# A routed feed-forward kernel: last table parts by the age of the rows, a row buffer for each block of sums, and the closing sums under the last nine tiles

## What was changed

- The join in pieces: the VectorE chain for part 0 of the table, one piece until now, is cut in four and put between the evictions of the last diffusion body. `second_choice` and `place` are cut in two, and the subtraction for the low halves of the weights in four.
- Parts 1 and 2 of the table are ordered by the age of the rows: for each part the tiles whose rows all come from groups 0 to 5 stand first, then those with rows of group 6, then those with rows of group 7. Both are made in pieces between tiles 15 and 32, and the loop is written out up to tile 39.
- After result tile 55 all rows of blocks 0 to 5 are there (`OLD` was 63 and is 56), after tile 62 those of block 6 (`SIX`), after tile 70 those of block 7.
- Each of the 8 blocks has an SBUF buffer of its own for the rows that are read back (four buffers were used in turn). Block loads alternate with the last tile loads.
- The sums start in step 62 in place of step 68. The three that are left after the tiles use two PSUM banks in turn.

```diff
-FIRST_SUM = 68
+LOOP = 5 * UNROLL
+FIRST_SUM = 62
...
-OLD = (2 * TOKENS // NG * (NG - 2) - STARTS[1] * SLOT + E * (SLOT - 1)) // SLOT + STARTS[2]
+AGES = 3
+
+
+def tiles_of(groups):
+
+    return (groups * 2 * TOKENS // NG + E * (SLOT - 1)) // SLOT
+
+
+assert 2 * TOKENS // NG * (NG - 2) // SLOT <= STARTS[2]
+OLD = STARTS[2] + E
+SIX = tiles_of(NG - 1)
...
+        xr = sb("xr", [P, 2048], F32)
+        xn2 = xr[:, 0:1024].rearrange("p (q k d) -> p q k d", q=2, k=NC)
+        XR = xr[:, 1024:2048].bitcast(F16).rearrange("p (q h t n) -> p q h t n", q=2, h=2, t=NC)
+        ylast = sb("ylast", [P, 2048], F32)
...
-            return yin[n // 2 % len(yin)][:, n % 2 * OB // 2:(n % 2 + 1) * OB // 2]
+            return yin[n // 2][:, n % 2 * OB // 2:(n % 2 + 1) * OB // 2]
+
+        def spares(n):
+
+            return 1 if n <= NTILES - FIRST_SUM else 2
+
+        def sum_bank(n):
+
+            return ps[:, 3 - (n - NTILES + FIRST_SUM) % 2 if n >= NTILES - FIRST_SUM else 3, :].rearrange("p (i d) -> p i d", d=D)
 
         yin = [a.rearrange("p (i k d) -> p i k d", i=OB, k=2) for a in (
             z1w, uw, zb[:],
-            B[:, 2].rearrange("p a k n -> p (a k n)").bitcast(F32))]
+            B[:, 2].rearrange("p a k n -> p (a k n)").bitcast(F32), Vw[:], xx[:], xr[:], ylast[:])]
         assert at[0] <= 2 * 2 * NC * N
 
         ps = ctx.enter_context(nc.psum_tensor("ps", [P, 8, 512], F32))
         psT = ps[:, 0, :].bitcast(F16).rearrange("p (h n) -> p h n", h=2)
         psR = ps[:, 7, :]
+
+        def table_bank(part):
+
+            return psR[0:1, TAB:512] if part == 0 else ps[0:1, 3, :]
...
+            for t in range(WIDE, LOOP):
+                between(t)
+                step(t, t % UNROLL)
+            with eng.Fori(LOOP, end, UNROLL) as t0:
...
             def load_y(b):
-                if b >= len(yin):
-                    sp.wait_ge(s("combined"), 2 * (b - len(yin) + 1))
-                sp.dma_start(yin[b % len(yin)], ybuf[b * YB:(b + 1) * YB, :].rearrange("(p i k) d -> p i k d", i=OB, k=2)).then_inc(
-                    s(f"y_in{b % len(yin)}"), 16)
+                sp.dma_start(yin[b], ybuf[b * YB:(b + 1) * YB, :].rearrange("(p i k) d -> p i k d", i=OB, k=2)).then_inc(s(f"y_in{b}"), 16)
+
+            def results(tiles):
+                for n in range(NY):
+                    sp.wait_ge(s(f"put{n}"), 32 * ((tiles + NY - 1 - n) // NY))
 
             def store(b):
                 sp.wait_ge(s("combined"), 2 * (b + 1))
                 sp.dma_start(out_rows[:, b * OB:(b + 1) * OB, :], X[:, b * OB:(b + 1) * OB, :]).then_inc(s("out_st"), 16)
 
             load_tiles(STARTS[2], OLD + UNROLL)
-            for n in range(NY):
-                sp.wait_ge(s(f"put{n}"), 32 * ((OLD + NY - 1 - n) // NY))
-            for b in range(len(yin)):
-                load_y(b)
-            load_tiles(OLD + UNROLL, NTILES)
-            for b in range(len(yin), old_blocks):
-                load_y(b)
-            for b in range(old_blocks - 1):
-                store(b)
-            for n in range(NY):
-                sp.wait_ge(s(f"put{n}"), 32 * ((NTILES + NY - 1 - n) // NY))
-            for b in range(old_blocks, blocks):
-                load_y(b)
-            for b in range(old_blocks - 1, blocks):
+            results(OLD)
+            for n in range(NTILES - OLD - UNROLL):
+                load_tiles(OLD + UNROLL + n, OLD + UNROLL + n + 1)
+                if n < old_blocks:
+                    load_y(n)
+            results(SIX)
+            load_y(old_blocks)
+            store(0)
+            store(1)
+            results(NTILES)
+            load_y(old_blocks + 1)
+            for b in range(2, blocks):
                 store(b)
             sp.wait_ge(s("out_st"), 16 * blocks)
...
-            moves = [(q, k, half) for q in range(NP) for k in range(2) for half in range(2)]
+            moves = [(q, k, half) for k in range(2) for q in range(NP) for half in range(2)]
...
-            first_move = 11
+            first_move = 14
             for t in range(NTILES):
+                if t == 2:
+                    ln2_rstd(NG - 1, 1)
                 if t == 0:
                     group_moves(NG - 2, 0, 2)
                 elif t < 7:
                     group_moves(NG - 2, t + 1, t + 2)
-                if 1 <= t <= NP:
-                    ln2_rstd(NG - 1, t - 1)
+                if t == 1:
+                    ln2_rstd(NG - 1, 0)
                 if t == first_move:
                     route(NG - 1)
-                if t >= first_move and (t - first_move) % 3 == 0:
-                    n = (t - first_move) // 3
+                if t >= first_move and (t - first_move) % 2 == 0:
+                    n = (t - first_move) // 2
                     group_moves(NG - 1, n, n + 1)
                 put_tile(t)
...
-                if 2 <= t < 2 + NP:
-                    ln2_norm(NG - 1, t - 2)
-                    ln2_hi(NG - 1, t - 2)
-                if t == 5:
+                if 3 <= t < 3 + NP:
+                    ln2_norm(NG - 1, t - 3)
+                    ln2_hi(NG - 1, t - 3)
+                if t == 6:
                     rt_evac(NG - 1, 0)
                     rt_evac(NG - 1, 1)
-                if t == 7:
+                if t == 8:
                     expo(NG - 1)
...
             def sums(n):
-                act.wait_ge(s(f"y_in{n // 2 % len(yin)}"), 16 * (n // 2 // len(yin) + 1))
-                if n > 0:
-                    act.wait_ge(s("combined"), n)
-                copy(ps[:, 3, :].rearrange("p (i d) -> p i d", d=D), half(n)[:, :, 0, :]).then_inc(s("y_first"), 1)
+                act.wait_ge(s(f"y_in{n // 2}"), 16)
+                if n >= spares(n):
+                    act.wait_ge(s("combined"), n - spares(n) + 1)
+                if n >= NTILES - FIRST_SUM:
+                    act.wait_ge(s("h_parts"), NTILES)
+                copy(sum_bank(n), half(n)[:, :, 0, :]).then_inc(s("y_first"), 1)
...
+                if g == NG - 1:
+                    table_first()
                 v_lo(b1, 1, 0)
+                if g == NG - 1:
+                    table_shares(0)
                 next_lo(b1 + 1)
                 ln2_lo(h, 0)
                 v_lo(b1, 1, 1)
                 z_lo(b0, 0, (0, 1))
                 ln2_lo(h, 1)
-                z_lo(b0, 0, (2, 3))
+                z_lo(b0, 0, (2,))
+                if g == NG - 1:
+                    table_places(0)
+                z_lo(b0, 0, (3,))
                 bias_add(b1)
                 next_stats(b1 + 2)
+                if g == NG - 1:
+                    table_copy(0)
+                for c in range(NC - 1):
+                    z_lo(b1, 1, (c,))
+                    if g < 3:
+                        weights(g, c, NC)
+                first_choice(h)
+                z_lo(b1, 1, (NC - 1,))
                 if g < 3:
-                    weights(g)
-                if g == NG - 1:
-                    table_first()
-                z_lo(b1, 1, (0, 1, 2))
-                first_choice(h)
-                z_lo(b1, 1, (3,))
+                    weights(g, NC - 1, NC)
...
+            def ages_ends(part):
+
+                st = table_steps[part]
+                st.done(v.tensor_tensor(sizes[:], regs[:], first_row.unsqueeze(1).to_broadcast([P, AGES, E]), ALU.subtract))
+                v.tensor_copy(ends[:, 0], taken[:, 0:E])
+                st.wait()
+                st.done(v.tensor_scalar(sizei[:, 0], sizes[:], float(0 if part == 1 else SLOT - 1), None, ALU.add))
+                st.wait()
+                st.done(v.tensor_scalar(sizei[:, 1], sizei[:, 0], SLOT.bit_length() - 1, None, ALU.logical_shift_right))
+                st.wait()
+                st.done(v.tensor_copy(ends[:, 1:], sizei[:, 1]))
+                st.wait()
+                st.done(v.tensor_tensor(ends[:, 1:], ends[:, 1:], taken[:, 0:E].unsqueeze(1).to_broadcast([P, AGES, E]), ALU.max))
+                st.wait()
+
+            def ages_shares(part):
+
+                st = table_steps[part]
+                flat = lambda a: a.rearrange("p s e -> p (s e)")
+                v.tensor_copy(begin[:, 0:AGES * E], flat(ends[:, 0:AGES]))
+                st.done(v.tensor_tensor(sizes[:], ends[:, 1:], ends[:, 0:AGES], ALU.subtract))
+                st.wait()
+                st.done(v.tensor_tensor_scan(upto[:, 1:], k32[:, C_ONE:C_ONE + AGES * E], flat(sizes[:]), 0.0, ALU.mult, ALU.add))
+                st.wait()
+                if part == 1:
+                    st.done(v.tensor_scalar(upto[:, 1:], upto[:, 1:], float(STARTS[2] - STARTS[1]), None, ALU.min))
+                    st.wait()
+                    st.done(v.tensor_tensor(flat(sizes[:]), upto[:, 1:], upto[:, 0:AGES * E], ALU.subtract))
+                    st.wait()
+                v.tensor_scalar(jump[:, 0], upto[:, 1:], tile_no, None, ALU.is_le)
+                st.done(v.tensor_tensor(jump[:, 1], begin[:, 1:], begin[:, 0:AGES * E], ALU.subtract))
+                st.wait()
```

(115 more changed lines are left out.)

65 lines of the change are left out of this document (24 added, 41 removed).

## The computation

```python
def euler_step(h, _):                      # 8 steps, h starts as layernorm(x) @ fc_in_w.T + fc_in_b
    ax = jnp.einsum('nm,bmd->bnd', adj_mx, h)
    f = alph * 0.5 * (ax - h) + h @ w_eff - h + x0
    return (h + dt * f, None)

probs = jax.nn.softmax(flat @ router_w.T, axis=-1)
topk_probs, topk_idx = jax.lax.top_k(probs, 2)
topk_probs = topk_probs / (jnp.sum(topk_probs, axis=-1, keepdims=True) + 1e-09)
h = jax.nn.silu(einsum('nc,ehc->neh', flat, w1)) * einsum('nc,ehc->neh', flat, w3)
y = jnp.einsum('neh,ech->nec', h, w2)
out = jnp.einsum('ne,nec->nc', gates, y)

x = x + gnn(layernorm(x))
x = x + ffn(layernorm(x))
```

## The kernel as it stood

| what | value |
|---|---|
| time, median of 3 (lowest to highest) | 641.24 us (641.08 to 641.46) |
| the profiled execution: its time, its span | 642.61 us, 640.8 us |
| mean granted TensorE clock | 0.953 |
| busy: PE, DVE, ACT, POOL | 558.8 (87%), 416.6 (65%), 351.1 (55%), 317.3 (50%) us |
| HBM read, written | 22.27 MB, 24.58 MB |

### Its profile

One profiled execution on the slowest core, in us unless ns is written; L12 is line 12 of the kernel. 1 busy time (PEld: TensorE's weight loads), 2 busy tenths in 40 slices (PEclk: granted clock), 3 DMA queues, 4 the chain that ended last, 5 costly groups with the idle time before them and its releaser, 6 DMA issues.

```text
span 640.8 us, 15604 instructions
## 1 busy us (share of the span) xinstructions
PE 558.8 (87%) x5061; PEld 413.1 (64%) x5062; DVE 416.6 (65%) x1280; ACT 351.1 (55%) x762; POOL 317.3 (50%) x360
## 2 busy tenths in 40 slices
PE   3999998997999999999979978789999799999700
PEld 1545574664757566666747867678888688888600
DVE  4885457676867777776757758946566466666664
ACT  2335238465373646555344687647667476766620
POOL 2100012274474757476561777647777565655600
PEclk9999999898999999999989989989999899999855
DMA  6452000411010100111013433323444444335688
GB/s 204 131 186 88 2 1 1 154 37 32 19 41 32 36 28 32 33 36 36 32 40 62 82 74 88 78 57 91 96 97 128 97 94 92 89 87 151 237 262 262
DMA packets 88117, 54.85 MB, mean 86 GB/s; under 512 B 63925, under 2 KB 80821, under 8 KB 86634
## 3 DMA queue, kind: packets, MB, share of 16 engines
q1 hardware_dynamic: 79418, 35.79, 21.9%
q0 software_dynamic: 8640, 18.30, 8.8%
HBM read 22.27 MB, written 24.58 MB: 73 GB/s over the span
## 4 chain that ended last, share of the span: by engine, by line
PE 60%; DVE 15%; POOL 8%; ACT 5%; issue 5%; DMA 4%; SPq 2%; ACTq 0%; DVEq 0%; POOLq 0%
PE ps L1392 13%; PE ps L1393 13%; PE ps L1394 13%; PE ps L1642 7%; PE ps L1644 6%; PE ps L1643 6%; POOL slots L511 4%; POOL rstd L532 2%; DMA B<-ybuf 1%; ACT xn L649 1%; DVE stage L1331 1%; DVE gb L910 1%; DMA stage<-in_adj_t 1%; DVE B L1336 1%; POOL rstd L500 1%
## 5 line engine op out<-in xcount | busy, mean ns | idle before, releaser
L511 POOL DMA_INDIRECT slots<-pay,idx x128 | 130.9, 1023 | 92.5 <-DVE idx L1092 58.4
L567 POOL DMA_INDIRECT ybuf<-xu,B x142 | 136.5, 962 | 79.0 <-ACT xu L786 49.7
L1642 PE MATMUL ps<-B,W 128*128 128x256 f16 x426 | 118.0, 277 | 19.3 <-DVE stage L1331 10.2
L1644 PE MATMUL ps<-B,W 128*128 128x256 f16 x426 | 117.4, 276 | 0.0
L1643 PE MATMUL ps<-B,W 128*128 128x256 f16 x426 | 117.4, 275 | 0.0
L1349 DVE TENSOR_TENSOR B<-ps,B 128x768 f16<-128x768 f32 x55 | 52.7, 958 | 49.7 <-ACT B L590 46.2
L1392 PE MATMUL ps<-W,B 128*128 x426 | 78.9, 223 | 2.0 <-ACT xu L786 2.0
L1393 PE MATMUL ps<-W,B 128*128 x426 | 78.8, 224 | 0.0
L1394 PE MATMUL ps<-W,B 128*128 x426 | 78.7, 223 | 0.0
L1346 DVE SCALAR_TENSOR_TENSOR ps<-ps,stage 128x768 f32<-128x768 f32 x55 | 53.2, 967 | 30.4 <-ACT stage L772 30.2
L500 POOL TENSOR_TENSOR rstd<-var,mhalf 128x4 f32<-128x4 f32 x16 | 20.1, 1254 | 103.1 <-DVE var L825 102.9
(11 more groups left out here) (245 smaller groups left out, 1423.3 us busy)
## 6 DMA issues: line engine op xcount, KB each, us to landing
X<-in_x SPq DMA_DIRECT2D x8, 512.0 KB, 4.1
out_rows<-X SPq DMA_DIRECT2D x8, 512.0 KB, 4.9
stage<-in_w_t SPq DMA_DIRECT2D x2, 1364.0 KB
ybuf<-xu,B POOLq DMA_INDIRECT x142
slots<-pay,idx POOLq DMA_INDIRECT x128, 2.4
gb<-ybuf SPq DMA_DIRECT2D x2, 1024.0 KB, 5.3
ub<-ybuf SPq DMA_DIRECT2D x2, 1024.0 KB, 7.7
zb<-ybuf SPq DMA_DIRECT2D x2, 1024.0 KB, 9.0
```

The lines of the kernel that those rows point to most:

```text
L511: nc.gpsimd.indirect_dma_start(out=slots, out_offset=bass.IndirectOffsetOnAxis(ap=places[:, k, tt:tt + 1], axis=0), in_=rows[:, tt, :], in ...
L567: nc.gpsimd.indirect_dma_start(out=ybuf, out_offset=bass.IndirectOffsetOnAxis(ap=XS[:, u, a, 0:1], axis=0), in_=Y[:, u % NY, a, :], in_off ...
L1642: mm(o, hi, XTf[:, u, 0], start=True, stop=False)
L1644: ins = mm(o, lo, XTf[:, u, 0], start=False, stop=True)
```

## Forecast, written ahead of the run

The prediction took TensorE's waits at the join and in the first tiles, and the sums, row loads and stores after the last result, to set the time: 641.2 - 17 - 4 - 2 + 6.5 = 624.7, predicted 625 us, range 617 to 632.

## On the chip

New time over old: 0.9647, so faster.

| | before | after |
|---|---|---|
| median of 4 runs each (lowest to highest) | 641.35 us (641.08 to 643.17) | 618.87 us (618.18 to 620.31) |
| ratio, 95% interval | | 0.9647 (0.9621 to 0.9673) |
| span of the profiled execution | 640.8 us | 618.5 us |
| granted TensorE clock, mean | 0.953 | 0.969 |

The kernel is 3.5% faster. Landmarks on the two timelines show where. They are the transposes that open a batch on TensorE, and then ScalarE's copy of each tile's result (`L786` before, `L819` after). Each column is one execution, so a stretch also holds what TensorE's clock did in that execution.

What follows compares the result with a forecast made beforehand.

Steps and rivals of the forecast that it cites:

- three stretches named: What sets the time: TensorE's waits at the join (4.3 us) and in the first tiles (10.2 us), and about 34 us at the end.
- the join: TensorE's 4.3 us wait for the first table part: 3 us off, and 1 us more through the clock.
- the first tiles: Of TensorE's 10.2 us wait for VectorE's hidden rows, perhaps 6 us go with the table chains of parts 1 and 2.
- after the last result: From 607.2 us, only block 7's load, adds and last store remain, ending at 624: 17 us less.
- table pieces under tiles 16 to 37: Table chains return in six pieces under wide tiles, each delaying VectorE's step some 0.7 us: 4 us back.
- sums under the tiles: Steps with a sum grow 1.1 us to about 4.25 us; for six hidden tiles (65 to 70), 6.5 us more.
- The slower side: Sums cost two steps' delay each, table pieces stall TensorE 1 us or more, row loads delay slots and writes: about 645 us.

## Review

### Why the prediction was right in its total and wrong in most of its terms

The forecast was 625 us and the kernel took 618.87. The direction was right, and so were the three stretches named, the join, the first tiles and the end. The 22.3 us between the two profiled executions are 20.8 gained by the result of tile 16, 12.5 given back under the later tiles, and 14.0 gained after the last result. The main causes are two. By tile 16 VectorE, ScalarE and GpSimd no longer stand in TensorE's way with table parts, weight subtractions and layer norms: TensorE waits less, and its granted clock, which fell behind such waits, is 1.00 in most of these stretches. At the end VectorE ran ten sums of 2.15 us after the last result, and in the kernel after it runs four, as eight are done under the last tiles, and each block has its own buffer; what this costs under the tiles counted in, the stretch from the result of tile 63 to the end took 46.4 us in place of 55.6.

That the total fell into the range is in part luck. Four terms came out lower than forecast, by 13.8 us together, and two higher, by 8.0 us.

| term | forecast | measured |
|---|---|---|
| weight subtractions in four pieces, diffusion bodies 1 and 2 | left out | -4.1 |
| the join | -4 | -3.9 |
| first tiles | -6 | -12.9 |
| table pieces under tiles 16 to 37 | +4 | +2.9 |
| slots of tile 40 | left out | +5.0 |
| sums under the tiles | +6.5 | +4.8 |
| after the last result | -17 | -14.0 |
| sum | -16.5 | -22.2 |

The join came out as forecast, and so did its parts. The forecast was 3 us less waiting and 1 us through the clock. From the transposes of batch 15 to result 0 TensorE was idle for 3.2 us less (5.3 against 2.1) and busy for 0.7 us less for the same products, at a granted clock of 0.95 in place of 0.91. The wait of 4.3 us for the first table part is gone whole, and a wait of 2.1 us for the first slots, not foreseen, stands in its place. The clock's part varies: in the executions in which the clock stayed at 1.00 here, the same code took 1.5 to 2.1 us less.

1. **The first tiles were the term that missed most.** The forecast took the 10.2 us for which TensorE waited for hidden rows as all that could be won, put the cause on the table chains of parts 1 and 2, and took 6 of them as won. Result 0 to result 16 shrank by 12.9 us: TensorE was idle for 8.5 us less and busy for 4.4 us less, at a granted clock of 1.00 in place of 0.95. In the kernel before only 4.0 of the 10.2 us came behind instructions of the table chains, which begin at 401.4 us, and there the waits have another row, of TensorE for the table itself:

```profile
PE ps L1642 <- DVE stage L1331: 10.2, 7, 3.4
PE ps L1642 <- DVE stage L1279: 2.8, 1, 2.8
```

`L1279` is the copy of the table. Between results 10 and 16, where these chains stood, 8.8 us were gained. With both tables put back in one piece behind the routing this stretch lengthened by 8.7 us and the kernel by 7.8 us (626.64 us; 6.9 us by the ratios) and took the 29.4 us that it had taken before the change, so the place of the tables carries this part.

The other 4.1 us were gained by result 10, ahead of the first instruction of these chains. 3.3 of them were gained by result 5, and the kernel before shows the cause in one chain of waits (timelines of ScalarE and of VectorE):

```profile
368.51 1.65 ACT L649 ACTIVATE xn<-X,shift,rstd 128x128 f32<-128x128 f32 x4 [1.91 <-POOL shift L534]
```

```profile
371.12 1.09 DVE L1331 SCALAR_TENSOR_TENSOR stage<-ps,stage 128x256 f32<-128x256 f32 x3 [3.85 <-ACT stage L765]
```

ScalarE waited for GpSimd's `shift` of the last group's layer norm, VectorE for ScalarE, and TensorE for VectorE, 3.4 us until 371.79. The change runs ScalarE's part of this layer norm one tile later, and there it doesn't wait for `shift`. This is read from the two traces; no run put it back alone.

2. **Pieces under tiles 16 to 37 cost less than forecast**: 2.9 us, 3.4 us by the run with the tables put back, where 4 us were expected. Five pieces of 1.1 to 1.5 us stand there, so one costs some 0.6 us. In a step VectorE has 0.3 to 0.4 us of idle that another order can use, and a piece uses that of the step behind it too: behind the piece that began at 412.18 us the next product came after 2.71 us in place of some 3.1.

3. **The subtractions of the weights were not looked at.** They stand in diffusion bodies 1 and 2, and the forecast began at the join. In the kernel before, one such instruction of 3.0 us, and later three of 1.2 us, stood ahead of evictions that TensorE waited for, and TensorE's clock there was 0.96 of full speed from batch 2 to batch 7. In pieces between the evictions this stretch is 4.1 us shorter. Only 1.4 us of it is waiting; 2.7 us is TensorE's busy time for the same products, at a clock of 1.00. With the pieces joined again it was back at 96.2 us. That run's total, 621.92 us, is not clear of the kernel after (1.7 us more by the ratios).

4. **The slots of tile 40 were not foreseen.** The forecast looked at VectorE for what moved work delays, and not at GpSimd, where the change packs the last group's scatters into every second tile. Each scatter or result write takes 0.96 us and 0.30 us to the next, so two tiles, with four result writes and two scatters, ask for 7.6 us of GpSimd in 6.3 us. The last write of result 31 ended 9.1 us behind ScalarE's copy, where it had been 5.9, the slot load that waits for its buffer is late, the eight padding transfers behind it in the same queue (9.7 us) too, and TensorE waited 8.0 us for tile 40 instead of 3.9. With the scatters at every third tile that write ended 3.4 us behind, the wait was 3.2 us, and the kernel took 613.8 us, 5.1 us less.

5. **A sum under a tile lengthened VectorE's step from 3.16 to 4.04 us**, where 4.25 was forecast. The mechanism was right: the adds stand behind VectorE's second hidden instruction in order, and can't use the 0.88 us for which it waits for ScalarE. The forecast added instruction times, but the first add and the next tile's product each began some 0.08 us before the recorded end of the instruction ahead.

6. **After the last result 14.0 us were gained, not 17.** The forecast's parts were 4.8 us until block 7 may be read, 5.3 for its load, 2.5 for the adds and 4 for the last store; measured were 3.9, 6.3, 3.1 and 6.4. So the last store is most of the 3 us by which the term was too large. From 606 us on the transfer engines are nearly all busy, with the load of block 7 and then the stores, and the last store ended 6.4 us after VectorE, where it was 3.8 in the kernel before. The six stores stand behind the wait for the last result in the queue that issues them; no run moved them ahead of it, so what that order costs isn't shown.

The forecast was right that sums under the tiles shorten the end, but they are not needed for it. With the sums back at the last tiles the kernel took 621.0 us (ratio 0.9662 against 0.9647, intervals overlapping), and with the early row loads taken away as well 619.33 us (0.9647): no difference is shown. What makes up for it is the second PSUM bank, which then serves eight sums. With one bank for the late sums the kernel took 625.89 us, 6.6 us more (6.2 us by the ratios; 2.15 us a sum against 1.33). So sums under the tiles and late sums in two banks each bring those 6 us, in place of each other. In the kernel after it is the place under the tiles that brings them: it makes the stretch behind the last result 3.7 us shorter than late sums in two banks do, and tiles 63 to 70 3.0 us longer. Late sums in one bank still left 30.4 us after the last result in place of 33.6; these 3.2 us go with a buffer for each block, as the last two row loads no longer stand behind five stores, but no run took the buffers alone away. The age order is the means to read rows back earlier, and with late sums this had no effect on the time.

The Trainium skill states in "DMA: Bandwidth & Descriptors" (Issuing engines are not separate DMA queues) that transfers run on the same 16 engines and interleave, whichever engine started them. The trace of the run with early row loads and late sums agrees that loads under way together slow each other: a slot load issued behind a row load of 1 MB took 8.56 us to land, and TensorE waited 1.8 us for it. Both came from the same queue there, so this trace doesn't show the part on different issuers. In the kernel after TensorE never waited for slots between 563 and 600 us, as each step is VectorE's 4.04 us anyway.

7. **The slower side did not come.** It needed pieces of the table that cost 1 us and more each, and row loads that hold up the tiles. (The 25 us that it put on top of 624.7 us make 650 and not 645.) The pieces cost some 0.6 us each, the sums 0.9 us, and TensorE didn't wait for slots under the last tiles. The one slot load that cost time, that of tile 40, was held up by GpSimd.

### What to carry to other kernels

Ask for each moved piece which in-order queue takes it up and how much of that queue's idle time stands where the piece will stand; work moved from a stretch where TensorE waits to one where a little slack exists was worth 8.7 us and cost 3.4. To tell what a wait costs besides itself, compare TensorE's busy time for the same products at both clocks: of 4.1 us gained in the diffusion bodies 2.7 were busy time. Before hiding a serial chain at the end under other work, look whether a second buffer cuts it where it is: here a second PSUM bank did as much as the hiding. Check GpSimd's rate as well when its transfers are packed more densely; it was 20% over its step here, and the wait showed a dozen tiles later as a wait for a load.

### What the runs showed of the hardware

An indirect transfer of 128 rows occupies GpSimd for 0.96 us, with 0.30 us to the next, also when nothing else is waited for: 1.26 us each. Stores of 512 KB, several under way, ran at about 345 GB/s together with the transfer engines busy for 90% and more (609 to 616 us in the kernel after). The granted clock of TensorE stood at 0.66 from 330 to 340 us in the kernel before, where TensorE waited for the first table part and was busy for 6.53 of 10 us, and at 0.74 from 480 to 500 us in the kernel after, around the wait of 8.0 us for slots; these are means of the two levels, 1.00 being 2.4 GHz and 0.50 being 1.2 GHz. In the stretches from batch 2 to batch 7 and from result 0 to result 16 of the kernel after it is 1.00. From batch 15 to result 0 the same products kept TensorE busy for 32.07 us in the kernel after, with a clock of 0.83 from 330 to 340 us, and for 30.47 us in the run with the scatters at every third tile, whose clock stayed at 1.00. The code is the same up to there.

```profile
330.00:340.00 10.00, 6.53 (x29) 3.40 (x30) 4.20 (x23) 1.81 (x5) 3.57 (x4) 0.66 0.17 42
```

```profile
480.00:500.00 20.00, 13.13 (x124) 11.42 (x125) 5.77 (x6) 7.03 (x13) 7.80 (x9) 0.74 0.49 100
```

These are the busy times of TensorE, its weight loads, VectorE, ScalarE and GpSimd by stretch, and then the clock, DMA share and GB/s.
